# A four-layer graph network on one core: compare rows in PSUM, and high and low parts added in TensorE's accumulators

## The diff under test

In the edge stage the row that indices are compared with (`iota_p`, and from the third chunk on `iota_q`) is read from PSUM. The sum of gathered rows and edge products is written back into PSUM in place, for two units (8 tiles) at a time, and so are the ReLU and the low part that follow. The counts of a chunk, which VectorE reduced from `q_hot`, are now made by 22 matmuls on `q_hot` into one accumulator, and the running counts by 22 more into another, with one matmul each for the chunks before. The turned one-hots go through two PSUM banks in turn, with ScalarE's copy of 4 tiles cut in two. In the attention, the high and low part of each maximum and of each query product are two matmuls into one accumulator each, where they were side by side in one matmul and added by VectorE's reductions; the mark of empty slots becomes a bound that a minimum applies.

```diff
-        q_cntf = sb("q_cntf", [P, NB])
-        q_cnt = sb("q_cnt", [P, NB], F16)
-        q_sum = [sb(f"q_sum{n}", [P, NB], F16) for n in range(2)]
+        taken = [sb(f"taken{n}", [P, NB]) for n in range(2)]
...
-        mt = [sb(f"mt{n}", [P, UNIT, D]) for n in range(3)]
-        Y = [sb(f"Y{n}", [P, UNIT, 2 * D + 1], F16) for n in range(3)]
+        Y = [sb(f"Y{n}", [P, 2 * UNIT, 2 * D + 1], F16) for n in range(3)]
...
-        ps_ta = ps[:, 3:5, :].rearrange("p b (t k n) -> p (b t) k n", k=2, n=P)
-        ps_gat = [ps[:, 5 + n, 0:UNIT * D].rearrange("p (t f) -> p t f", f=D) for n in range(2)]
+        ps_fill = [ps[:, 3 + n, :] for n in range(2)]
+        ps_gat = [ps[:, 5 + n, :].rearrange("p (t f) -> p t f", f=D) for n in range(2)]
         ps_z = ps[:, 7, 0:2 * D + 1]
         ps_x = ps[:, 1, 408:408 + NB]
-        ps_dt = ps[:, 2, :]
+
+        ps_taken = ps[0:1, 1, 408 + NB:408 + 2 * NB]
+        ps_iota_p, ps_iota_q = ps[:, 2, 0:P], ps[:, 2, P:P + NB]
...
+        FILL = {}
+        for g_ in range(NU):
+            for kind in (0, 1, 2):
+                if kind != 1 or unit(g_)[3] > 2:
+                    FILL[g_, kind] = len(FILL)
+
+        def turned_at(g):
+            return FILL[g, 1 if unit(g)[3] > 2 else 0] + 1
+
+        def fill_tiles(g, kind):
+            return range(2 * kind, min(2 * kind + 2, unit(g)[3]))
+
+
+        def pair(g):
+            i, u = divmod(g, UNITS)
+            return i * PAIRED + u // 2, u % 2 == 1 or u == UNITS - 1
+
+        def pair_end(m):
+            i, v = divmod(m, PAIRED)
+            return i * UNITS + min(2 * v + 2, UNITS)
+
+        def pair_tiles(m):
+            i, v = divmod(m, PAIRED)
+            t0 = 2 * UNIT * v
+            return i, t0, min(2 * UNIT, TILES - t0)
...
-                w = 2 * HEADS + 1
+                w = HEADS + 1
                 for t in range(TILES):
-                    last = pe.matmul(ps[:, 4, t * w:(t + 1) * w], dh[n % 3][:, t * P:(t + 1) * P], VB[:, t, :], start=True, stop=True)
+                    for lo, hi in ((0, HEADS + 1), (HEADS + 1, 2 * HEADS + 1)):
+                        last = pe.matmul(ps[:, 4, t * w:t * w + hi - lo], dh[n % 3][:, t * P:(t + 1) * P], VB[:, t, lo:hi], start=lo == 0, stop=lo > 0)
                 last.then_inc(S("mx"), 1)
 
             def node_to_edge(n):
                 pe.wait_ge(S("qm"), n + 1)
                 if n >= 1:
                     pe.wait_ge(S("logit"), n)
-                w = 4 * HEADS
-                for bank, (lo, hi) in zip((3, 7), HALVES):
-                    for t in range(lo, hi):
-                        last = pe.matmul(ps[:, bank, (t - lo) * w:(t - lo + 1) * w], dT[n % 3][:, t * P:(t + 1) * P], QM[:, n, :], start=True, stop=True)
+                w = 2 * HEADS
+                for t in range(TILES):
+                    for half in range(2):
+                        last = pe.matmul(ps[:, 3, t * w:(t + 1) * w], dT[n % 3][:, t * P:(t + 1) * P], QM[:, n, half * w:(half + 1) * w],
+                                         start=half == 0, stop=half == 1)
...
-                TT(VB[:, :, HEADS:2 * HEADS], v, VB[:, :, 0:HEADS], ALU.subtract).then_inc(S("parts"), 1)
+                TT(VB[:, :, HEADS + 1:2 * HEADS + 1], v, VB[:, :, 0:HEADS], ALU.subtract).then_inc(S("parts"), 1)
 
             def node_max(n):
                 dve.wait_ge(S("mx"), n + 1)
-                w = 2 * HEADS + 1
+                w = HEADS + 1
                 v = ps[:, 4, 0:TILES * w].rearrange("p (t f) -> p t f", f=w)
-                TS(c50[:, :], v[:, :, 2 * HEADS], 0.5, -BIG, ALU.is_lt, ALU.mult)
-                do(dve.tensor_reduce(ms[:, :, :], v[:, :, 0:2 * HEADS].rearrange("p t (a h) -> p t h a", a=2), AX, ALU.add))
-                do(TT(ms[:, :, :], ms[:, :, :], c50[:, :].unsqueeze(2).to_broadcast([P, TILES, HEADS]), ALU.add))
+
+                do(TS(c50[:, :], v[:, :, HEADS], 0.5 * BIG, None, ALU.subtract))
+                do(TT(ms[:, :, :], v[:, :, 0:HEADS], c50[:, :].unsqueeze(2).to_broadcast([P, TILES, HEADS]), ALU.min))
...
-                for bank, (lo, hi) in zip((3, 7), HALVES):
-                    v = ps[:, bank, 0:(hi - lo) * 4 * HEADS].rearrange("p (t a k) -> p t k a", a=2, k=2 * HEADS)
-                    last = dve.tensor_reduce(QE[:, lo:hi, :], v, AX, ALU.add)
-                do(last)
-                do(STT(LQ[:, :, :], QE[:, :, 0:HEADS], scale_s[:, 3:4], KWT[n % 2][:, :, :].rearrange("p h t -> p t h"), ALU.mult, ALU.add))
+                v = ps[:, 3, 0:TILES * 2 * HEADS].rearrange("p (t k) -> p t k", k=2 * HEADS)
+                do(STT(LQ[:, :, :], v[:, :, 0:HEADS], scale_s[:, 3:4], KWT[n % 2][:, :, :].rearrange("p h t -> p t h"), ALU.mult, ALU.add))
                 do(STT(LQ[:, :, :], LQ[:, :, :], 0.01, LQ[:, :, :], ALU.mult, ALU.max))
-                STT(LQ[:, :, :], QE[:, :, HEADS:2 * HEADS], -1.0 / MDOWN, LQ[:, :, :], ALU.mult, ALU.add).then_inc(S("logit"), 1)
+                STT(LQ[:, :, :], v[:, :, HEADS:2 * HEADS], -1.0 / MDOWN, LQ[:, :, :], ALU.mult, ALU.add).then_inc(S("logit"), 1)
...
-            do(dve.memset(VB[:, :, 2 * HEADS:2 * HEADS + 1], 1.0))
+            do(dve.memset(VB[:, :, HEADS:HEADS + 1], BIG))
...
-                pe.matmul(ps_x, tri16[:, :], q_cnt[:, :], start=True, stop=False)
-                pe.matmul(ps_x, ones16[:, :], q_sum[c % 2][:, :], start=False, stop=True).then_inc(S("before"), 1)
+                for dst, w in ((ps_x, tri16), (ps_taken, ones16)):
+                    for u in range(U):
+                        last = pe.matmul(dst, w[:, :], q_hot[:, u, :], start=u == 0, stop=c == 0 and u == U - 1)
+                    if c > 0:
+                        last = pe.matmul(dst, ones[0:1, 0:w.shape[1]], taken[c % 2][0:1, :], start=False, stop=True)
+                last.then_inc(S("before"), 1)
...
-            def turn_and_count(g):
+            def fill(g, kind):
                 i, u, t0, n = unit(g)
+                if (g, kind) not in FILL:
+                    return
+                f = FILL[g, kind]
                 pe.wait_ge(S("hots"), g + 1)
-                if g >= 1:
-                    pe.wait_ge(S("ta_kept"), g)
-                for k in range(n):
-                    t = t0 + k
-                    last = pe.matmul(ps_ta[:, k, :, :], r_hot[g % 3][:, k, :], ident_and(i % 2, t), start=True, stop=t < NB)
-                    if t == NB:
-                        last = pe.matmul(ps_ta[:, k, 1, :], ident8, ident8, start=False, stop=True)
-                last.then_inc(S("ta"), 1)
-
-            def turn_dst(g):
-                i, u, t0, n = unit(g)
-                pe.wait_ge(S("hots"), g + 1)
-                if g >= 1:
-                    pe.wait_ge(S("dt_kept"), g)
-                for k in range(n):
-                    last = pe.matmul(ps_dt[:, k * P:(k + 1) * P], d_hot[i % 2][:, t0 + k, :], ident8, start=True, stop=True)
-                last.then_inc(S("dt"), 1)
+                if f >= 2:
+                    pe.wait_ge(S("fill_kept"), f - 1)
+                if kind == 2:
+                    for k in range(n):
+                        last = pe.matmul(ps_fill[f % 2][:, k * P:(k + 1) * P], d_hot[i % 2][:, t0 + k, :], ident8, start=True, stop=True)
+                else:
+                    for k in fill_tiles(g, kind):
+                        t, at = t0 + k, 2 * P * (k % 2)
+                        last = pe.matmul(ps_fill[f % 2][:, at:at + 2 * P].rearrange("p (k n) -> p k n", k=2), r_hot[g % 3][:, k, :], ident_and(i % 2, t),
+                                         start=True, stop=t < NB)
+                        if t == NB:
+                            last = pe.matmul(ps_fill[f % 2][:, at + P:at + 2 * P], ident8, ident8, start=False, stop=True)
+                last.then_inc(S("filled"), 1)
 
             def gather(g):
                 i, u, t0, n = unit(g)
-                pe.wait_ge(S("ta_kept"), g + 1)
-                if g >= 2:
-                    pe.wait_ge(S("mixed"), g - 1)
+                m = pair(g)[0]
+                pe.wait_ge(S("fill_kept"), turned_at(g))
+                if m >= 2:
+                    pe.wait_ge(S("split"), m - 1)
                 if g == 0:
                     pe.wait_ge(S("table_ready"), 1)
                 for k in range(n):
                     t = t0 + k
                     q = t if t < NB else i
                     for half in range(2):
-                        last = pe.matmul(ps_gat[g % 2][:, k, :], TA[:, i % 2, 0, t * P:(t + 1) * P], G[:, q, half, :], start=half == 0, stop=half == 1)
+                        last = pe.matmul(ps_gat[m % 2][:, t - 2 * UNIT * (u // 2), :], TA[:, i % 2, 0, t * P:(t + 1) * P], G[:, q, half, :], start=half == 0, stop=half == 1)
                 last.then_inc(S("gathered"), 1)
 
             def scatter(g):
                 i, u, t0, n = unit(g)
-                pe.wait_ge(S("split"), g + 1)
+                m = pair(g)[0]
+                pe.wait_ge(S("split"), m + 1)
                 if u == 0 and i >= 1:
```

(136 more changed lines are left out.)

## The computation

```python
# layer 0: messages from gathered source rows and edge attributes, summed per destination
Y = relu(concat([H[src], Xe], axis=1) @ M_W.T + M_b)
Z = segment_sum(Y, dst)
H_next = relu(concat([H, Z], axis=1) @ U_W.T + U_b)
...
# layer 2: attention with 4 heads of 16
logits = leaky_relu(w_k[src] + w_q[dst] + w_e, 0.01)
seg_max = segment_max(logits, dst)
ex = exp(logits - seg_max[dst])
attn = ex / segment_sum(ex, dst)[dst]
out = segment_sum(hn[src] * attn, dst)
...
x = layernorm(x + layer(x))
```

## The kernel as it stood

| what | value |
| --- | --- |
| median of the runs | 4115.56 us (4107.88 to 4116.1) |
| profiled execution, its own time | 4112.81 us |
| profiled execution, span | 4110.9 us |
| VectorE busy | 3075.0 us, 75% |
| TensorE busy | 2567.6 us, 62% |
| GpSimd busy | 2044.9 us, 50% |
| ScalarE busy | 1760.7 us, 43% |
| granted TensorE clock, mean | 0.836 |
| last indirect DMA lands, edge stage | about 2328 us |
| attention stage | about 2780 to 3655 us |

### Its profile

One profiled execution on the slowest core, in us unless ns is written; L12 is line 12 of the kernel. 1 busy time (PEld: TensorE's weight loads), 2 busy tenths in 40 slices (PEclk: granted clock), 3 DMA queues, 4 the chain that ended last, 5 costly groups with the idle time before them and its releaser, 6 DMA issues.

```text
span 4110.9 us, 80939 instructions
## 1 busy us (share of the span) xinstructions
PE 2567.6 (62%) x31311; PEld 2059.3 (50%) x31311; DVE 3075.0 (75%) x5877; ACT 1760.7 (43%) x3279; POOL 2044.9 (50%) x2034
## 2 busy tenths in 40 slices
PE   3555555655555555555555559885777767739593
PEld 2444444544444444454444445455666666735252
DVE  5888888888888888888888650238999999980405
ACT  1466566656565665565665610003444444410000
POOL 4677777777777777777777400003333333300000
PEclk9788888888888888888888879997777898759796
DMA  7456565565566555565654337543444444435461
GB/s 170 154 204 215 210 209 185 185 223 204 191 219 217 200 195 185 207 220 184 215 197 152 112 151 287 237 187 119 155 155 155 155 155 155 155 129 225 167 258 38
DMA packets 224920, 753.81 MB, mean 183 GB/s; under 512 B 68653, under 2 KB 82797, under 8 KB 218264
## 3 DMA queue, kind: packets, MB, share of 16 engines
q1 hardware_dynamic: 171736, 690.67, 46.0%
q0 software_dynamic: 52800, 57.90, 4.7%
HBM read 433.12 MB, written 315.25 MB: 182 GB/s over the span
## 4 chain that ended last, share of the span: by engine, by line
POOL 42%; DVE 19%; PE 18%; issue 15%; ACT 3%; SPq 1%; DMA 1%; POOLq 0%; DVEq 0%; ACTq 0%
POOL cells L2118 42%; PE ps L1394 13%; DVE MB L1896 4%; ACT MB L1771 2%; DVE SC L1845 1%; SPq L1979 1%; DVE SC L1849 1%; PE ps L1680 1%; DVE QE L1881 1%; PE ps L1407 1%; ACT HK L1760 1%; PE ps L1286 1%; DVE VL L1851 1%; DVE LQ L1883 1%; DVE m L1869 1%
## 5 line engine op out<-in xcount | busy, mean ns | idle before, releaser
L2118 POOL DMA_INDIRECT cells<-rows,idx x1628 | 1767.3, 1086 | 553.5 <-issue 494.8
L2170 PE MATMUL ps<-hot,r_hot 128*128 128x256 fp8e4 x2450 | 442.8, 310 | 975.7 <-DVE hot L2397 947.0
L2273 ACT ACTIVATE TA<-ps 128x1024 fp8e4<-128x1024 f32 (+1 forms) x637 | 634.1, 996 | 851.2 <-PE ps L2170 827.6
L2170 PEld LDWEIGHTS ps<-hot,r_hot 128*128 128x128 fp8e4 x2450 | 211.9, 106 | 1120.7 <-DVE hot L2397 1087.9
L2396 DVE TENSOR_TENSOR r_hot<-iota_p,RB 128x512 fp8e4<-128x512 f32 (+1 forms) x637 | 424.3, 666 | 235.1 <-DMA RB<-cells 231.6
L1810 POOL TENSOR_TENSOR step<-ext 50x129 f32<-50x129 f32 x49 | 92.1, 1881 | 1007.5 <-ACT ext L1779 1007.5
L1394 PE MATMUL ps<-AR,T 128*128 128x512 fp8e4 (+1 forms) x2744 | 532.3, 356 | 34.8 <-DVEq L1252 34.8
L2397 DVE TENSOR_TENSOR hot<-iota_p,RB 128x512 fp8e4<-128x512 f32 (+1 forms) x637 | 423.3, 665 | 0.0
L1394 PEld LDWEIGHTS ps<-AR,T 128*128 128x128 f16 x2744 | 270.7, 99 | 287.5 <-DVEq L1252 36.0
L2279 ACT CAST TD<-ps 128x512 fp8e4<-128x512 f32 (+1 forms) x637 | 361.7, 568 | 0.0
L2409 DVE SCALAR_TENSOR_TENSOR Y<-mt,Y 128x256 f16<-128x256 f32 (+1 forms) x637 | 263.8, 414 | 81.5 <-ACT Y L2292 81.1
(11 more groups left out here) (268 smaller groups left out, 4669.6 us busy)
## 6 DMA issues: line engine op xcount, KB each, us to landing
AR<-adj SPq DMA_DIRECT2D x196, 800.0 KB, 9.7
cells<-empty SPq DMA_DIRECT2D x49, 1750.0 KB
RB<-cells SPq DMA_DIRECT2D x49, 1750.0 KB, 7.9
xe<-edge_attr SPq DMA_DIRECT2D x73, 704.0 KB
d_hots<-hot SPq DMA_DIRECT2D x49, 800.0 KB
r_turned<-TA SPq DMA_DIRECT2D x49, 800.0 KB
adj<-TA SPq DMA_DIRECT2D x49, 800.0 KB
d_turned<-TD SPq DMA_DIRECT2D x49, 800.0 KB
```

The lines of the kernel that those rows point to most:

```text
L2118: g.indirect_dma_start(out=cells, out_offset=bass.IndirectOffsetOnAxis(ap=idx[c % 4][0:m, u:u + 1], axis=0), in_=rows[c % 4][0:m, u, :], i ...
L2170: last = pe.matmul(ps_ta[:, k, :, :], r_hot[g % 3][:, k, :], ident_and(i % 2, t), start=True, stop=t < NB)
L2273: act.activation(TA[:, i % 2, :, t0 * P:(t0 + n) * P].rearrange("p k (t n) -> p t k n", n=P), ps_ta[:, 0:n, :, :], ACT.Copy, scale=ONE8, s ...
```

## Timing with the edit

New time over old: 0.9547, so faster.

The changed kernel took 3925.42 us, the median of four runs (3918.61 to 3931.86), beside 4111.72 us before. The ratio is 0.9547, with a 95% interval of 0.9521 to 0.9574, so 186 us went. The profiled execution took 3931.86 us, with a span of 3930.0 us.

A forecast was written before the change was run, and what follows sets the result against it. The prediction took GpSimd's indirect DMAs to bound the edge stage and VectorE the attention. From 4115 us it took 165 us and 35 us to reach 3915 us, range 3845 to 4010.

The forecast's parts named there:

- That GpSimd sets the edge stage: Edge stage: GpSimd's indirect DMAs, 1087 ns each plus 0.30 us of issue, set the time, while VectorE idles 213 us.
- That two SBUF operands on VectorE hold GpSimd off: Edge stage: a DMA takes 1.62 us beside a comparison of two SBUF operands, 0.96 us beside a one-input reduction.
- That this alone makes the edge gain, 165 us: Edge stage: 1628 DMAs falling from 1086 to 960 ns would save 205 us; counted as 165 us.
- its other case: Slower outcome, chance 0.06: DMAs stay slow, pairing and fill banks add 0.1 us stalls, TensorE limits attention; about 4210 us.
- That `same_q` would cost some of the gain: Edge stage: the `same_q` products still read SBUF, so 165 us were counted instead of 205 us.
- the 960 ns that the forecast took as the floor: Edge stage: the time per indirect DMA if all 1628 fell from 1086 ns, saving 205 us.
- That a PSUM read costs VectorE 50 ns more: Edge stage: VectorE pays perhaps 50 ns per PSUM read, yet stays below GpSimd's new 27.9 us per chunk.
- the 27.9 of the forecast: Edge stage: GpSimd's forecast time per chunk in us, 22 times 1.26 us, which VectorE was to stay below.
- 0.7 us per attention row, 35 us: Attention: about 1.5 us of reductions leave VectorE per row; after matmul delays 0.7 us remain, 35 us over 49 rows.
- A full TensorE, which the forecast feared: Attention: doubled matmuls bring TensorE close to full; in the slower case it limits at 17.8 us per row.
- That nothing else moves: Whole kernel: the sum takes only 165 us and 35 us off 4115 us, with no term for other stages.

## Review

### Why the prediction was right, and where it missed

The forecast was 3915 us, from 165 us in the edge stage and 35 us in the attention. The kernel took 3925 us: in the traces the edge stage gave 189.5 us, the attention 3.1 us, and a stage that the change doesn't touch took 11.9 us more. The edge stage gave 24 us more than forecast and the attention 32 us less; that the total came out close is in part luck.

**That GpSimd sets the edge stage: right.** Its 1628 indirect DMAs, which scatter the edges' rows, went from a mean of 1086 to 967 ns, their last start moved by 193.3 us, and the stage's end by 189.5 us.

**That two SBUF operands on VectorE hold GpSimd off: right.** This is the main cause of the gain. With only the compare rows back in SBUF the kernel took 4038 us and its DMAs 1031 ns; with the gathered sums in SBUF too, 4068 us and 1046 ns. In the kernel before, each of the 166 DMAs that began well inside a `q_hot` or `hot` comparison (one-hot comparisons of two SBUF operands; from 400 to 1600 us) ended 0.83 us after the comparison did, so it had waited for the comparison's end; with one operand in PSUM none of 174 such DMAs took over 1.0 us. A 1.28 us comparison of two SBUF operands lay beside a DMA of 1.49 us, the same comparison with one operand in PSUM beside one of 0.95 us. The Trainium skill, "SBUF — State Buffer", section "SBUF: two separate sides", has VectorE and GpSimd share a port pair that a VectorE instruction with two SBUF inputs holds against a GpSimd instruction that reads SBUF; the traces agree (0.95 against 1.49 us).

**That this alone makes the edge gain, 165 us: mis-sized, and partly the wrong cause.** Operands moved to PSUM brought 132 us by the start of the last DMA (107 by the compare rows, 25 by the sums) and 142 us by the medians; 61 us, or 44 by the medians, came from the rest of the edge change. With all of these operands in SBUF and the counts of a chunk back on VectorE, leaving only the pairs of units, the two fill banks and the later scatter, the kernel still took 4049 us beside 4121 us for the kernel before, with DMAs of 1034 ns. The forecast put the pairs and banks at nothing, or at a loss in its other case. They don't shorten a one-hot comparison; from 400 to 1600 us 26% of the DMAs took over 1.0 us instead of 41%, so the comparisons meet the DMAs otherwise. Which of the three has that effect stays open. The 165 us were meant for the operands alone, which brought less.

**That `same_q` would cost some of the gain: nearly nothing.** This product of two SBUF operands stayed as it was. It still stretches a DMA now and then (1.16 us), but only 19 of 946 DMAs took over 1.0 us, and the mean of 967 ns lies close to the 960 ns that the forecast took as the floor.

**That a PSUM read costs VectorE 50 ns more: wrong, without effect.** The comparison took 663 ns, and 666 ns before. VectorE kept GpSimd's pace, as forecast (22 DMAs of 1.26 us are 27.7 us per chunk, not the 27.9 of the forecast; nothing hangs on it).

**0.7 us per attention row, 35 us: this step failed.** The attention goes over 49 rows of edges. The forecast took the reductions that leave VectorE (1.5 us a row; 73 us over the stage were measured) and charged short waits for the doubled query and maxima matmuls. It priced these matmuls where VectorE waits for their result. But TensorE takes its work in the order of the program, so everything behind them also moved: the sum of messages, the next source rows, ScalarE's copies and cast, VectorE's low part, and with it the next maxima, which the next query matmuls need. In one row that ring closed in 16.94 us where VectorE had needed 17.13. VectorE's waits for ScalarE and TensorE grew by 71 us, almost exactly what it saved. With the attention put back as it was, the kernel took 3930 us, the same; with the second matmul of each high and low pair left out, 3866 us, the stage 64 us shorter. A full TensorE, which the forecast feared, is not enough as the reason: with the query products alone in the accumulator and the maxima as before, TensorE idled 159 us for VectorE, and the stage still took 870.6 us, since the ring took 17.07 us a row. In the changed kernel both are near their limit, the ring and TensorE with 757 us busy of 857, and no run here took off the one without touching the other.

**That nothing else moves: right for the change, and 12 us off in the trace.** Between edge stage and attention, the linear update of the first layer ran at a lower granted clock in the traced execution. The instructions there are the same, and other kernels with them show either clock (last section), so this is a matter of the execution and not of the change.

### What to carry to other kernels

Where GpSimd issues indirect DMAs beside a busy VectorE, look at the spread of their durations: 0.96 us and up to 1.6 us for the same instruction says that something holds it off. If the long ones end at a fixed time after the same VectorE instruction, here 0.83 us, that instruction is what they waited for, and one operand in PSUM is worth trying even where VectorE itself is not the limit. Before moving work from the busiest engine to another, follow the ring of one iteration through all engines and note its smallest wait; here it was 0.19 us at ScalarE's cast and 0.62 us at TensorE, and a saving larger than that slack turns into waits. Work added to an in-order queue is charged to everything behind it, not only to the reader of its result.

### What the runs showed of the hardware

The granted clock of TensorE differed for the same instructions in the same place. The windows of before over the linear update (stretch, its length, busy us of PE, PEld, VectorE, ScalarE and GpSimd, granted clock, DMA share, GB/s):

```profile
2371.70:2389.90 18.20, 17.62 (x147) 17.49 (x147) 7.59 (x25) 8.49 (x19) 0.00 (x0) 0.90 0.80 320
```

and of the changed kernel:

```profile
2182.30:2212.60 30.30, 29.99 (x147) 29.80 (x147) 7.55 (x24) 8.39 (x19) 0.00 (x0) 0.50 0.92 371
```

The same 147 matmuls took 17.62 us at a mean of 0.90, and 29.99 us at 0.50 throughout, which is the lower level of 1.2 GHz. TensorE had idled 4.3 us ahead of them in both. Before, six of the matmuls took 1.38 us at first and 0.78 us from 2375.5 us on; after, they stayed at 1.38 us. That is the 11.9 us that this stage took longer. It doesn't come from the change: of the eight kernels traced, all with the same instructions there, two ran this stretch at 0.50. With the attention as before and the edge stage of the changed kernel the 147 matmuls took 17.54 us at 0.90, and the stage 416.4 us; with the second matmuls left out they took 30.02 us at 0.50, and the stage 424.4 us. The four runs of the changed kernel lie in two pairs, 3931.9 and 3931.3, 3919.6 and 3918.6 us; the profiled one is of the upper pair. That this clock makes the difference between the pairs fits in size, but only one of them was traced.

The Trainium skill, "TensorE: Matmul & The Clock Gate", section "Part 1: The HAM clock gate (the "warmup" mystery)", says that the throttled state is the default and activity releases it; for this stretch the trace disagrees: PE was busy 29.99 of 30.30 us, and the clock stayed at 0.50.

In the attention, more work on TensorE came with a lower granted clock: 0.72 with 757 us busy, 0.80 with 623 us. Its small matmuls didn't suffer visibly (50 query matmuls 1.50 us, 100 of half the columns 2.84 us).
